# The order of steps, banks and empty products laid anew in an eight-core transformer kernel

**Profiler page.** How to read it: one execution, slowest core, us unless ns; L and a number is a source line. 1 busy time by engine, 2 the same in 40 slices (tenths; PEclk the granted TensorE clock), 3 DMA queues, 4 the chain that set the end, 5 groups by cost and what they waited for, 6 DMA issues and landing times.

```text
span 206.7 us, 6606 instructions; the slowest of 8 cores (201.6 to 206.7 us)
## 1 busy us (share of the span) xinstructions
PE 178.5 (86%) x2807; PEld 101.1 (49%) x2807; DVE 132.8 (64%) x260; ACT 117.1 (57%) x149; POOL 67.2 (33%) x151
## 2 busy tenths in 40 slices
PE   7586886889999997999999999977998599879991
PEld 2133343343434252588786668765873333333360
DVE  3479798998999987706602202222255898998554
ACT  5944346846796877584597786220400805557950
POOL 5677204944455566112146221000001034410200
PEclk9979999999999998899999999997899999999999
DMA  3779450410064535000001001350000340000000
GB/s 78 212 248 238 116 156 5 132 36 10 0 132 117 177 71 141 0 3 3 3 0 41 3 0 39 75 204 6 0 3 3 103 127 5 6 10 11 6 5 25
DMA packets 11214, 13.18 MB, mean 64 GB/s; under 512 B 3496, under 2 KB 9440, under 8 KB 11120
## 3 DMA queue, kind: packets, MB, share of 16 engines
q1 hardware_dynamic: 10032, 11.84, 21.2%
q10 hardware_dynamic: 1152, 0.92, 1.8%
HBM read 6.93 MB, written 0.16 MB: 34 GB/s over the span
## 4 chain that ended last, share of the span: by engine, by line
PE 55%; DVE 30%; issue 7%; ACT 2%; POOL 2%; DMA 2%; SPq 0%; DVEq 0%; ACTq 0%
PE psum L988 22%; DVE neg_max L632 18%; PE psum L1130 8%; PE psum L993 5%; PE psum L1109 4%; PE psum L995 4%; PE psum L1079 4%; PE psum L994 4%; PE psum L1002 2%; ACT probs L918 2%; DMA x_in<-x 2%; PE psum L1035 1%; DVE heads_inv L669 1%; DVE rest L600 1%; DVE normed_h L516 1%
## 5 line engine op out<-in xcount | busy, mean ns | idle before, releaser
L918 ACT ACTIVATE probs<-psum 128x1024 f32<-128x1024 f32 (+1 forms) x64 | 56.3, 919 | 28.9 <-PE psum L1109 28.6
L632 DVE TENSOR_REDUCE neg_max<-psum 128x2 f32<-128x1024 f32 (+2 forms) x64 | 66.7, 1086 | 4.9 <-PE psum L1083 4.5
L958 ACT ACTIVATE probs<-psum,col 128x512 f32<-128x512 f32 (+1 forms) x40 | 23.6, 644 | 26.0 <-PE psum L995 17.9
L1130 PE MATMUL psum<-probs,v_ones 128*32 128x256 f32 (+3 forms) x384 | 33.8, 435 | 0.1
L988 PE MATMUL psum<-expert_w_out,probs 128*32 128x128 f32 x1024 | 30.8, 274 | 2.4 <-issue 2.4
L988 PEld LDWEIGHTS psum<-expert_w_out,probs 128*32 128x32 f32 x1024 | 27.6, 110 | 5.2 <-issue 5.1
L814 DVE SCALAR_TENSOR_TENSOR acc<-psum,gate,acc 128x128 f32<-128x128 f32 x32 | 9.8, 347 | 31.4 <-PE psum L988 31.4
L1326 POOL TENSOR_SCALAR_AFFINE_SELECT probs<-probs 128x512 f32<-128x512 f32 x32 | 20.9, 661 | 23.0 <-ACT probs L918 22.8
L1109 PE MATMUL psum<-q_stack,k_stack 64*128 64x256 bf16 (+3 forms) x192 | 22.3, 295 | 4.7 <-DVE neg_max L632 1.5
L1079 PE MATMUL psum<-k_stack,q_stack 64*128 64x512 bf16 (+3 forms) x136 | 19.8, 315 | 3.5 <-DVE neg_max L632 2.4
L1109 PEld LDWEIGHTS psum<-q_stack,k_stack 64*128 64x128 bf16 x192 | 7.1, 94 | 22.3 <-issue 7.5
(11 more groups left out here) (163 smaller groups left out, 226.9 us busy)
## 6 DMA issues: line engine op xcount, KB each, us to landing
raw_in<-w_expert_in SPq DMA_DIRECT2D x4, 512.0 KB, 5.3
expert_w_out<-w_expert_out SPq DMA_DIRECT2D x4, 512.0 KB, 6.5
k_stack<-part SPq DMA_DIRECT2D x14, 128.0 KB, 2.4
q_stack<-part SPq DMA_DIRECT2D x10, 128.0 KB, 2.3
projs<-proj SPq DMA_DIRECT2D x1, 512.0 KB
q_stack<-k_stack SPq DMA_DIRECT2D x4, 128.0 KB, 5.5
k_stack<-part ACTq DMA_DIRECT2D x4, 128.0 KB, 3.4
win<-w_in SPq DMA_DIRECT2D x1, 512.0 KB, 5.7
```

What stands on the lines that cost most here:

```text
L632: eng.tensor_reduce(neg_max[:, q % 2, :, xs[0]:xs[-1] + 1, i], src, AX_X, ALU.max, negate=True).then_inc(vector_done.sem, 1)
L918: eng.activation(dst, src, ACT.Exp, scale=SCALE).then_inc(probs_ready.sem, 1)
L958: ins = eng.activation(probs[:, order.slot[step[:-1]], 2 * k + f, some], two_banks(step)[:, f, some], ACT.Gelu_apprx_tanh if layer else AC ...
L1130: ins = eng.matmul(sum_bank[COLUMN * c:COLUMN * c + V_COLS, q0:q1], v_ones[u][:, j, g // 2 * QH + c, col0:col0 + V_COLS], probs[:, order.s ...
```

**Old kernel.**

| what | value |
|---|---|
| median of three runs | 206.12 us (206.09 to 208.5) |
| profiled execution, its own time | 208.42 us |
| its span on the slowest cores (3 and 7) | 206.7 us |
| spans of cores 0 to 7 | 204.6, 202.3, 201.6, 206.7, 206.4, 203.8, 203.1, 206.7 us |
| granted clock of cores 0 to 7, mean | 0.992, 0.980, 0.989, 0.975, 0.961, 0.970, 0.978, 0.962 |
| granted clock in the first 32 us, cores 0 to 7 | 1.00, 0.95, 0.95, 0.95, 0.84, 0.84, 0.89, 0.84 |
| TensorE busy in the 6 us from 136 to 142 us, cores 0 to 7 | 4.41, 6.00, 6.00, 3.27, 4.90, 5.82, 5.82, 6.00 us |
| busy on core 3: TensorE, VectorE, ScalarE, GpSimd | 178.5 (86%), 132.8 (64%), 117.1 (57%), 67.2 (33%) us |
| chain that ended last, core 3 | TensorE 55%, VectorE 30%, "issue" 7% |

**Computes.**

```python
xn = _layernorm(x)
# layer 0: causal attention, plus a whole transformer block of its own on the same xn
x = x + attn_causal(xn, w_qkv, w_out, b_out) + block(xn)
#   block: h = ln(xn)*g1+b1; a = attn_causal(h)@Wo + bo + xn; h2 = ln(a)*g2+b2
#          w = softmax over the top 2 of 8 router logits of h2
#          block = a + sum_e w_e * (gelu(h2 @ w1_e + b1_e) @ w2_e + b2_e)      w1_e: 128 x 512
xn = _layernorm(x)
# layer 1: attention without a mask, and a top-2-of-8 expert layer, 128 x 128 experts
x = x + attn(xn, W_query, W_key, W_val, W_out) + moe(xn, router_w, w_in, w_out)
```

**Patch.** The order of all steps and their banks is new, and so are the empty products: 15 ahead of the first transposes in place of 11, and 82 ahead of 34 steps in place of 34 ahead of 6. The counts and kinds of all other instructions stay. The fifth step L stood behind most of the layer 0 expert products (`FFFF4F6G0LF2GG`); it now stands ahead of the first E, as do the other four. The first L moves from ahead of the first projections to behind the first scores.

```diff
--- before.py
+++ after.py
@@ -28,7 +28,7 @@
 OWN_TILES = TILES // 2
 TILES_OF = (TILES, OWN_TILES)
 
-EARLY = 11
+EARLY = 15
 HEAD_PAIRS = HEADS // 2
 PARTS = 3
 HALF = 64
@@ -68,8 +68,17 @@
 
 
 WARM = {
-    ('max', 0, 2, 0, 1, 0): 7, ('max', 0, 1, 1, 2, 1): 5, ('expert_out', 0, 1, 0, 0): 1, ('turn', 0, 'y'): 17,
-    ('max', 0, 0, 3, 1, 0): 2, ('max', 0, 1, 2, 0, 0): 2
+    ('project', 0, 1, 0): 4, ('max', 0, 1, 0, 0, 0): 5, ('max', 0, 1, 0, 2, 0): 1, ('max', 0, 1, 0, 2, 1): 1,
+    ('max', 0, 1, 0, 3, 0): 2, ('max_turn', 0, 1, 0): 1, ('max', 0, 1, 1, 2, 0): 2,
+    ('scores', 0, 1, 0, 0, 0): 1, ('max', 0, 1, 1, 2, 1): 1, ('max', 0, 1, 1, 3, 0): 1,
+    ('max', 0, 1, 2, 1, 0): 4, ('max_turn', 0, 1, 1): 2, ('max_turn', 0, 1, 3): 1, ('max', 0, 0, 3, 1, 0): 1,
+    ('scores', 0, 0, 2, 0, 0): 1, ('turn', 0, 'y'): 17, ('project', 0, 2, 1): 3, ('max', 0, 2, 0, 0, 0): 1,
+    ('max', 0, 2, 0, 1, 1): 3, ('expert_in', 0, 1, 1, 0): 3, ('expert_in', 0, 1, 1, 1): 1,
+    ('max_turn', 0, 2, 0): 1, ('max', 0, 2, 1, 0, 0): 1, ('expert_out', 0, 1, 0, 0): 4,
+    ('max', 0, 2, 1, 1, 1): 2, ('expert_out', 0, 1, 0, 1): 1, ('values', 0, 2, 0, 0): 1,
+    ('expert_out', 0, 1, 0, 3): 5, ('values', 0, 2, 0, 3): 4, ('scores', 0, 2, 2, 0, 0): 2,
+    ('scores', 0, 2, 2, 1, 0): 1, ('scores', 0, 2, 3, 1, 0): 1, ('expert_out', 0, 1, 1, 3): 1,
+    ('out_project', 0, 2): 2
 }
 
 ATTENTIONS = ((0, 1), (0, 0), (0, 2))
@@ -124,11 +133,11 @@
 
 
 SCORE = """
-AAAAA1CCBLA5A2M2AM5ABKKKAKNCAM2M4A3M4M2A6BA0M2T5M0M2AAM5M2D1M5S0S2M5M0S2AM4T6S0M2M4NVCKM2S0VM4WKM2S4M0S4T6M2M0VM4M2S
-0D6S4M2M0VS4T6VM4S2M0VS4S2S0M5VM2VM5S0M2VS4M0T6S2M4S0VS2M0S4LH6S2VS0S2S4VS0VM4T3VM0S3M5VM0S2VM4S0M2LH6WS0VS4S1VS4T3M
-0LH2WS5FVFS0S2VS5VS0S2F6S4VF1VS5M3FE5FE3E0E5O4F3O6VM3WO1M4S2O0VM0M4WE2E0E4E2O0WT1VS3O2VHWS4S0O3S4S0VO2S0VVS4E2HHE0VV
-HE3E5WO1O5E2O6HE2HO5O0R1E4E2H1O5O6O2FFF4F6G0LF2GGD0I3KM3FM1M5KFI3FM0I5KM2YI0T6M4M2M4S0J3J2S4M0VT6M2VS5M0M2S5M0VS4M2J
-6VVT4S0M2J6S4S0M2VS5VVS0T2S3H2S0VVS4S0G2VVS2G6S4VJ0VVGJ1VJ2H3J6H4
+AAACAA5A0CA2AM2M0KM2ACBAKACM4M0KA3M4D6A2T1M4M0M3S5LM0M3KNM5A2S0M3M5S0T4WS2M0KM5AM3S0KAVAM5VS0M2M5S0D4S5S0M2VT4M5S2WL
+M0VS5M2VM5M0S3S5M3LT0S1M5M3VBS5M0VS3M5BVM0S2M5LVS2M0M2M5S0VS2T4VM0S5M2M0S4H6S2VS0S4VS0S2VT4VVM0S2M5H4NS0VS2S5S0M2VVS
+4WLM0H6S3S0T5VFM5S3VS2S0VVS3FF2HVS5M0S3F2VE5M0E2E0M5VVM0S2FE4WFO0O3T2E0E4E2E0S5O2WO4VS0S5S2O4E5E0VO3F5WO2HVWS0S2R6O4
+O3E0WE4HO6VHHVE2E0HE4E2O1KO4O3O2H3O0O4FFF3F0I3F5D6G0I1M3FM5M0GFFKM2KI0GI3T0M4M2YM0J6S2M4J6S0M2VM5VS3J1T0S5M3M0J2VS3M
+5S0VT4M2S0M4VVS2M0S5VS3J2VT1J6S2S0H5VVS3S0VG2S5VS3VG1VVVJ5H0J5H3G
 """
 
 
```

**Estimate beforehand.** TensorE was taken to bound the kernel from 86 to 153 us, with VectorE almost always busy before that. Sum for the slowest core: 206.1 - 4.2 - 0.5 = 201.4 us, 201.8 with some core still disturbed; range 198.3 to 205.2 us.

**Outcome.** Change in run time: -4.6%.

The kernel after takes 199.26 us (median of four, 196.78 to 200.49); the kernel before, run beside it, 206.57 us (206.09 to 208.5). The ratio is 0.954, with a 95% interval from 0.942 to 0.966, so that of 206.6 us some 9.5 us are gone.

What follows compares the result with a forecast made beforehand.

Steps and rivals of the forecast that it cites:

- a pause among the expert products: Expert products on core 3: a 2.37 us standstill beside layer 1's weight loads, plus slow products behind it; 4.2 us saved.
- the stage ahead of them: Everything up to the first expert product: 0.5 us saved in the sum.
- the rest of the experts' stage: Expert products, 86 to 153 us: TensorE busy nearly all the time; no gain counted besides the pause.
- 1.8 us of half clock: Behind the pause on core 3: nine products start 0.43 us apart instead of 0.23, together 1.8 us.
- a better clock at the start: First projections on cores 4 and 7: new empty products lift a granted clock of 0.84, saving 1 to 1.6 us.
- four more empty products: Ahead of the first transposes: four more early empty products cost 0.3 us.
- at most 1 us for the order: Between start and expert products: VectorE almost always busy with the same work, so the new order gives at most 1 us.
- the many new ones in layer 1: Empty products in layer 1, at the end: they mostly fill idle time, counted as 0.
- The way to the other side: Pause comes with another transfer; 48 further empty products, half on the path, cost 5.5 us: 207.4 us; chance of slower 0.05.

**Why the prediction was wrong.**

It said 201.8 us, 4.3 us less than before. The kernel after takes 199.26 us, within the range that was given, but its gain of 4.6% (9.5 us) is over twice the forecast one. The main cause of the measured outcome is the new order and the new empty products together: the order shortens the stage up to the first expert product and the stage of the expert products, and the empty products keep TensorE's clock up (a mean of 0.991 to 1.000 on the eight cores, 0.932 to 0.969 with the new order and the old empty products). With the new order and the old empty products the ratio was 0.988; with the old order and the new empty products 1.030; with both 0.954.

Two terms of the sum failed, in opposite directions: 4.2 us for a pause among the expert products were too much, 0.5 us for the stage ahead of them, which gave 6.2 us (median of the cores), too little. Besides, nothing was put down for the rest of the experts' stage, which gave 2.5 us. That the time still fell into the range is luck.

**The pause among the expert products.** The prediction read a gap of 2.37 us between expert products on core 3, beside the loads of layer 1's expert weights, added 1.8 us of half clock behind it, and took 4.2 us off the time. The cause was right: with only these two loads moved ahead of the expert products, the stage of the expert products fell from up to 71.1 us to 66.3 to 66.5 us on all eight cores. The step that failed is to take the whole of it off the time. The time is that of the slowest of eight cores, and core 7 needed the same 206.7 us as core 3 with a stop of only 0.45 us; it came to its first expert product at 89.6 us. With the loads alone moved the ratio was 0.9965 (0.9925 to 1.0006), 0.7 us of 207.2, and from one execution to the next another core was the slowest (0, 1, 2, 3 or 5). The sum also took what was read in an execution of 208.42 us off a median of 206.1 us. That TensorE waits for late instructions in the gap was argued in the prediction, and no run tested it by itself; the transfers of instructions in the trace fit it, as the last section tells.

**The front.** The prediction gave the stage up to the first expert product 0.5 us in its sum: 1 to 1.6 us for a better clock at the start, less 0.3 us for four more empty products, at most 1 us for the order, since VectorE "is almost always busy with the same work". (These parts add up to at least 0.7 us.) This term failed most. The stage fell from 85.4 to 89.6 us (median 86.2) to 79.3 to 82.6 us (median 80.0). The start gave even more than was counted for it: the first maximum came at 14.0 us in place of 16.0 (medians). The step that failed is the one behind it, at most 1 us for the order: the way from there to the first expert product fell from 70.4 to 65.8 us. The runs part it. With the new empty products in the old order the clock of the front was 0.98 to 1.00 and the median front 86.7 us; with the new order and the new empty products ahead of layer 1 it was 80.6 us: the order is worth 6 us there, at full clock. With the new order and the old empty products the front took 81.2 to 89.1 us: without the clock the slowest core keeps next to nothing of it.

How the order gets 6 us out of a stage that VectorE fills can be read from two cores that both have full clock. Core 0 of the old order with the new empty products reaches its first maximum at 15.1 us, the sum that ends the first attention at 76.9 and the first expert product at 85.9; core 3 of the kernel after at 14.2, 71.9 and 79.8. Of the 6.1 us, about 1.0 lie ahead of the first maximum, 4.1 between it and the sum, 1.1 behind. For the middle part, to the end of the sum, the windows of VectorE on the two cores are (window, length, busy time, granted clock, DMA share, GB/s):

```profile
15.10:77.60 62.50, 57.60 (x67) 1.00 0.35 92
...
14.15:72.50 58.35, 56.05 (x67) 1.00 0.61 154
```

VectorE is idle for 4.9 us in one and 2.3 us in the other, and its own work is 1.55 us shorter. So the "same work" has two more parts: its gaps, and its own length. Of the 1.55 us, 1.3 are four operations that took 2.41 us on the one core and 1.11 us on the other. Their length hangs on GpSimd. It shows most on core 7 of the kernel before, where the timeline of VectorE shows these four at 3.28 us together,

```profile
17.26 3.28 DVE L516 TENSOR_SCALAR normed_x<-x_in,mean_var,rstd 128x128 f32<-128x128 f32 x4
```

and the timeline of GpSimd two operations in the same stretch, which had been held up there by a load that came late for the bias split:

```profile
15.14 0.39 POOL L1332 CAST bias_part<-ebias 8x256 bf16<-8x256 f32 x1 [2.39 <-DMA ebias<-expert_bias]
...
17.42 2.26 POOL L1299 TENSOR_TENSOR part<-rest,part 128x512 bf16<-128x512 f32 x2
```

On the other seven cores of the kernel before the four took 1.1 to 2.1 us. On core 4 of the same kernel GpSimd was done with its two (at 19.0 us) before VectorE began the four, and they took 1.11 us:

```profile
20.06 1.11 DVE L516 TENSOR_SCALAR normed_x<-x_in,mean_var,rstd 128x128 f32<-128x128 f32 x4
```

In the kernel after the bias split stands later, GpSimd's two operations run while VectorE takes maxima, and VectorE's four take 1.11 us on core 7 too:

```profile
16.59 1.11 DVE L525 TENSOR_SCALAR normed_x<-x_in,mean_var,rstd 128x128 f32<-128x128 f32 x4
```

The Trainium skill, "SBUF — State Buffer", section "Who interferes with whom", says that VectorE and GpSimd share a pair of ports, which one instruction holds for its whole length, and that a tensor_scalar can need it while a tensor_reduce never does. The traces agree: 3.28 us beside a GpSimd operation, 1.11 us without one. No run changed this alone, and which part of the order closed VectorE's gaps stays open.

**The experts' stage beyond the pause.** The prediction called it bound by TensorE and saw no other gain in it. That step missed what the order moved out: nine steps with the values became seven there, eight score steps seven, four maxima three. By the trace of core 2 the busy times of their products (values, scores, maxima, masks) fell by 1.41, 0.52, 0.22 and 0.25 us, 2.4 us in all, and the stage without a pause fell from 66.3 (the kernel before with the loads moved early) to 63.8 us. This work went into idle time of TensorE in the front.

**The empty products.** The prediction counted 0 for the many new ones in layer 1. The tail is indeed as long after as before (49.9 and 50.0 us, medians). But they are not without effect there: with the new order and only the old empty products in layer 1 the tail of one core took 54.3 us at a clock of 0.79, and the ratio was 0.966. The Trainium skill, "TensorE: Matmul & The Clock Gate", section "What's actually happening", says that the clock is either 1.2 or 2.4 GHz and follows recent activity; the traces agree, with products of core 3 before 0.43 us apart behind its pause and 0.23 us ahead of it.

**The way to the other side.** The prediction's case for a slower kernel was that empty products fall on the path. That mechanism exists: in the old order the same empty products make the tail 56.3 us long instead of 50.0 and the kernel 3.0% slower. In the new order they fall into gaps.

**What to carry to other kernels.**

Where a time is that of the slowest of several cores, a disturbance seen on one core is worth only what the next slowest core leaves of it: set the stages of all cores side by side before taking it off. Empty products that hold TensorE's clock belong to one order of the work; the same set was worth 3.4 points of ratio in the order it was laid for (0.988 to 0.954) and cost 3 points in another. An engine that is "always busy" can still give time: look at how long its operations take beside those of its neighbour, and at its gaps, before calling its work fixed.

**What the runs showed of the hardware that was not expected.**

Loads of 1 MB issued among dense small products can stop TensorE for up to 2.4 us with no engine in the trace that it waits for. In the kernel before, the stop was 2.37 us on core 3, 1.27 and 1.28 us on cores 0 and 4 and 0.18 to 0.45 us on cores 5, 6 and 7; with the loads put back into the kernel after it was 1.38 to 1.65 us on cores 1, 4 and 7. Whether the clock falls behind such a pause differs: it did behind the 2.37 us, and did not behind those of 1.27 to 1.65 us.

The trace also has the transfers of instructions (queue q8, kind "instruction", 16 KB each), and they fit late instructions. In the kernel before, the stop stands ahead of the same 17 products on all six cores that have one. From the start of one transfer to that of the last one ahead of these products it is 5.81 and 6.27 us on cores 2 and 1, which had no stop, 7.66 to 8.33 us on cores 6, 5 and 7, 8.85 and 8.96 us on cores 4 and 0, and 10.09 us on core 3. On the six cores TensorE goes on 1.3 to 1.6 us behind the end of this transfer.

The loads in the front may have a price as well. On core 6 of the kernel after, a copy of 32 KB for the row maxima, issued at 32.7 us behind expert weights and stacks, landed 6.4 us later (median of such copies 1.9 us). TensorE waited, and then 32 products took 1.78 us, where core 7 needs 1.08:

```profile
39.15 0.39 PE L1118 MATMUL psum<-q_stack,k_stack 64*128 64x512 bf16 x2 [1.87 <-DMA q_stack<-maxT]
39.47 1.78 PE L997 MATMUL psum<-projs,normed_T_x 128*32 128x128 f32 x32
```

The granted clock from 40 to 44 us was 0.61 there. Core 6 has the latest first expert product (82.6 us, 79.3 on core 7), and sets the end. On all eight cores this copy landed 3.4 to 6.4 us after its issue, and 1.8 to 1.9 us after it in the old order with the new empty products; no run moved these loads alone.
